# Turning the softmax by two DMA transposes, high part and low part apart

**Trace summary.** The page is one execution under the profiler, slowest core; times in us unless marked ns, Lnnn a source line. Parts: engine busy times, 40 slices in busy tenths (PEclk is TensorE's granted clock), DMA queues, the critical chain, the costliest instruction groups (busy, mean ns, idle before and its releaser), DMA issues.

```text
span 814.4 us, 12628 instructions
## 1 busy us (share of the span) xinstructions
PE 774.8 (95%) x4771; PEld 466.9 (57%) x4771; DVE 599.7 (74%) x1110; ACT 434.0 (53%) x941; POOL 242.9 (30%) x374
## 2 busy tenths in 40 slices
PE   9999999999999999999999999999999999941998
PEld 3446476666666666666666666665544444420445
DVE  5976467788777878767778777898777459989531
ACT  5545447555566655655655555555630019782920
POOL 0720323456334366343456434434300000000000
PEclk9999999999999999999999999999999999985999
DMA  9643145766546666555765547888772000000011
GB/s 319 138 137 117 39 90 133 169 130 156 104 105 159 154 140 145 102 130 122 177 139 137 127 98 136 157 180 150 140 119 46 1 0 1 1 0 0 27 39 39
DMA packets 212044, 87.59 MB, mean 108 GB/s; under 512 B 178832, under 2 KB 195472, under 8 KB 211984
## 3 DMA queue, kind: packets, MB, share of 16 engines
q1 hardware_dynamic: 211984, 86.79, 47.3%
HBM read 31.72 MB, written 10.75 MB: 52 GB/s over the span
## 4 chain that ended last, share of the span: by engine, by line
PE 79%; DVE 10%; DMA 4%; POOL 3%; ACT 2%; issue 1%; SPq 1%; ACTq 0%; DVEq 0%; POOLq 0%
PE bank L338 21%; PE bank L514 12%; PE bank L446 12%; PE bank L430 10%; PE bank L418 9%; PE bank L583 7%; PE bank L450 6%; DVE arena L777 3%; DVE stats L1127 1%; DVE arena L1117 1%; DMA arena<-arena 1%; POOL arena L1204 1%; ACT arena L591 1%; POOL arena L1160 1%; DMA arena<-in_ctx_t 1%
## 5 line engine op out<-in xcount | busy, mean ns | idle before, releaser
L338 PE MATMUL bank<-arena 128*128 128x256 f16 (+1 forms) x1872 | 260.1, 292 | 1.1 <-DVE arena L777 1.1
L338 PEld LDWEIGHTS bank<-arena 128*128 128x128 f16 x1872 | 182.9, 98 | 83.3 <-DVE arena L777 1.3
L1160 POOL TENSOR_SCALAR arena<-arena,rsum 128x256 f32<-128x256 f32 x256 | 133.8, 523 | 288.6 <-DVE rsum L836 274.4
L777 DVE SCALAR_TENSOR_TENSOR arena<-bank,arena 128x512 f16<-128x512 f32 x160 | 109.7, 689 | 113.1 <-ACT arena L591 112.9
L777 DVE SCALAR_TENSOR_TENSOR arena<-arena 128x512 f16<-128x512 f32 (+4 forms) x198 | 171.9, 882 | 19.8 <-ACT arena L591 18.9
L591 ACT ACTIVATE arena<-bank 128x512 f16<-128x512 f32 x160 | 94.7, 596 | 159.0 <-PE bank L430 98.9
L591 ACT ACTIVATE arena<-arena 128x512 f16<-128x512 f32 (+4 forms) x173 | 135.4, 807 | 48.8 <-POOL arena L1190 15.0
L634 ACT ACTIVATE arena<-bank,nmax 128x256 f32<-128x256 f32 x256 | 117.9, 472 | 47.6 <-DVE nmax L828 46.0
L446 PE MATMUL bank<-arena 128*128 128x512 f16 x512 | 121.0, 379 | 0.7 <-ACT arena L591 0.7
L514 PE MATMUL bank<-arena 128*128 128x512 f16 x507 | 109.8, 379 | 0.2 <-DVE stats L1058 0.2
L430 PE MATMUL bank<-arena 128*128 128x512 f16 x384 | 93.4, 379 | 2.5 <-DMA arena<-arena 2.5
(11 more groups left out here) (102 smaller groups left out, 503.8 us busy)
## 6 DMA issues: line engine op xcount, KB each, us to landing
arena<-in_w_units SPq DMA_DIRECT2D x33, 256.0 KB, 3.7
w_ready<-arena SPq DMA_DIRECT2D x33, 256.0 KB, 3.2
arena<-in_wq SPq DMA_DIRECT2D x32, 256.0 KB, 3.4
arena<-in_wo SPq DMA_DIRECT2D x32, 256.0 KB, 3.5
arena<-in_x SPq DMA_DIRECT2D x2, 1024.0 KB, 11.6
out<-arena SPq DMA_DIRECT2D x7, 256.0 KB, 2.0
arena<-arena SPq DMA_TRANSPOSE x72, 4.3
arena<-in_wk SPq DMA_DIRECT2D x4, 256.0 KB, 4.8
```

The source lines that it names most:

```text
L338: last = nc.tensor.matmul(bank, a(i, c), b(j, c), start=start and c == 0 and n == 0, stop=stop and c == chunks - 1 and n == 2)
L777: return nc.vector.scalar_tensor_tensor(out=dst, in0=src, scalar=scale, in1=part, op0=ALU.mult, op1=ALU.subtract)
L1160: done = nc.gpsimd.tensor_scalar(p_s[:, t % 2, :, hh, :], p_s[:, t % 2, :, hh, :], rsum[:, t % 2, hh:hh + 1], P_SCALE, ALU.mult, ALU.mult)
```

**Old kernel.**

| what | before |
|---|---|
| time of the profiled execution, us | 816.17 |
| its span, us | 814.4 |
| TensorE matmul busy, us | 774.8 (95%) |
| VectorE, ScalarE, GpSimd busy, us | 599.7, 434.0, 242.9 |
| TensorE busy in 370 to 490 us (of 120.00) | 120.00 |
| TensorE busy in 490 to 560 us (of 70.00) | 70.00 |
| TensorE busy in 560 to 600 us (of 40.00) | 36.78 |
| granted clock in these three stretches | 1.00, 1.00, 1.00 |
| DMA share in these three stretches | 0.61, 0.83, 0.64 |
| transposes within the core's memory (x72), median from issue to landing, us | 4.3 |

**Reference program.**

```python
hidden = concatenate([context, latents], axis=1)          # 128 + 128 positions
q = (latents @ Wq).reshape(b, q_len, 4, 8, 128)
k = (hidden @ Wk).reshape(b, 256, 4, 128)
v = (hidden @ Wv).reshape(b, 256, 4, 128)
attn = softmax(einsum('bqhgd,bkhd->bhgqk', q, k) * scale)
out = einsum('bhgqk,bkhd->bqhgd', attn, v).reshape(b, q_len, 4096)
x = x + out @ Wo
```

**Modification.** The one transpose of a step becomes two of 128 x 512. The first waits for ScalarE's high part, the second for VectorE's low part, and each has a semaphore of its own. The value product takes the four passes that read the turned high part first, and waits for the turned low part ahead of its last two.

```diff
+        pt_lo_loaded = [sem("pt_lo_loaded0"), sem("pt_lo_loaded1")]
...
             def turn_p(t):
 
+                sp.wait_ge(p_hi, t + 1)
+                sp.dma_start_transpose(pt_s[:, t % 2, 0].rearrange("p c (h t) -> p (c h) t", h=4),
+                                       p_16[:, t % 2, 0]).then_inc(pt_loaded[t % 2], 16)
                 sp.wait_ge(p_lo, t + 1)
-                sp.dma_start_transpose(pt_s[:, t % 2].rearrange("p r c (h t) -> p (r c h) t", h=4),
-                                       p_16[:, t % 2].rearrange("p r n -> p (r n)")).then_inc(pt_loaded[t % 2], 16)
+                sp.dma_start_transpose(pt_s[:, t % 2, 1].rearrange("p c (h t) -> p (c h) t", h=4),
+                                       p_16[:, t % 2, 1]).then_inc(pt_lo_loaded[t % 2], 16)
...
                 pe.wait_ge(pt_loaded[t % 2], 16 * (t // 2 + 1))
-                for c in range(2):
-                    for n, (i, r) in enumerate(((0, 0), (0, 1), (1, 0))):
+                for n, (i, r) in enumerate(((0, 0), (1, 0), (0, 1))):
+                    if n == 2:
+                        pe.wait_ge(pt_lo_loaded[t % 2], 16 * (t // 2 + 1))
+                    for c in range(2):
                         mm = nc.tensor.matmul(banks[OB][:, :], kv[:, g + 1, 2 + i, (c * B + b) * P:(c * B + b + 1) * P],
                                               pt_s[:, t % 2, r, c, :], start=c == 0 and n == 0, stop=c == 1 and n == 2)
```

**Forecast.** TensorE was taken to bound the attention steps. Minus 1 to 1.5 us of waits, plus 0.5 to 1 us of queue cost, gave about minus 0.4 us: 815.6 us, range 813.6 to 819.0 us.

**Outcome.** Run time stayed within half a per cent, down by 0.31%.

The kernel takes 814.14 us (median of 9 runs, 813.17 to 815.22) against 816.76 us before (9 runs, 815.93 to 817.34). The ratio is 0.9969, with a 95% interval of 0.9961 to 0.9977: 0.31% faster, about 2.6 us. The profiled execution took 814.1 us and has a span of 812.3 us.

A forecast was written before the change was run, and what follows sets the result against it.

The forecast's parts named there:

- The steady steps gain nothing: Steady attention steps: TensorE full, transpose in place some 4.6 us early, so issuing by half 1.2 us sooner gains nothing.
- The last steps gain: Last attention steps: three product waits on the transpose's landing make up 2.5 us; 1 to 1.5 us come back.
- four of six passes (about 1 us) can run before the low half is needed: Value product in the last steps: high half lands first, so about 1 us of passes overlaps the wait.
- The queue's cost of 0.5 to 1 us: SyncE's queue, last steps: one more issue per step pushes the second half back 0.2 to 1 us a step.
- The strongest way to a slower kernel: Steps fetching turned weights: a half costs nearly a whole, the queue bounds; four steps at about 1 us, 819.5 us.
- no change within 0.2%: Whole kernel: time stays within 0.2% of before; chance 0.52.
- a gain above that: Whole kernel: faster by over 0.2%; chance 0.22.

The follow-up runs named there:

- the kernel with the joint wait: Changed kernel, high half still issued early, but the product waits for both halves ahead of its first pass; 814.17 us, ratio 0.9973.

**Why the prediction was right, and where its sum was wrong.**

**The main cause.** The kernel is 0.31% faster (2.6 us of 816.8) because three waits of TensorE in the last steps of the attention, for the turned softmax, shrank from 2.5 to 0.5 us in all. They stood ahead of the value products of steps 59, 60 and 63, and were 0.76, 1.35 and 0.43 us long. With the split in the last 8 of 64 steps alone the kernel took 814.05 us, the same as with all steps split (814.14 us). With the high half's transpose held back until the low part was ready and the product made to wait for both halves, the waits came back (3.0 us) and the time with them, 816.63 us against 816.57 us before.

**The steady steps gain nothing: right.** The prediction put TensorE as the bound there, 120.00 us busy of 120.00, and the transpose some 4.6 us early. From the product of step 0 to that of step 58 the two traces need exactly the same 451.96 us. The product's six passes still take 1.46 us.

**The last steps gain: right in place, too small in size.** The forecast was 1 to 1.5 us back of the 2.5 us of waits; 2.0 us came back in the waits and 2.36 us in the stretch from the product of step 58 to the end of the attention (34.43 us before, 32.07 us after). The step that failed is the term "four of six passes (about 1 us) can run before the low half is needed". It counted only what TensorE can do meanwhile. The change has a second lever of nearly the same size: when the high half has gone out ahead, what is left to issue after VectorE's low pass is half a transpose, which lands in 3.0 us in place of 4.3 us.

Each lever was measured without the other, by the same stretch in one profiled execution. With the product waiting for both halves, so that the shorter landing alone works, 1.90 us stay; with the high half issued late, so that the overlap alone works, 1.85 us stay. The times of all runs put the first at 0.27% (0.17 to 0.38%) and the second at 0.17% (0.09 to 0.26%), so the two may be less alike than the traces show.

They do not add up, since there was too little to win. Two of the three waits were 0.76 and 0.43 us, less than either lever moves (1.0 and 1.3 us), and both are gone with either of them, but for 0.13 us within the product of step 59 when the high half is late (1.59 in place of 1.46 us). At step 60 either lever leaves a wait of 0.9 us and both together 0.46 us.

That landing grows less than in proportion to the size is also what the Trainium skill says. Its page "DMA: Bandwidth & Descriptors", section "Anatomy of one DMA — SWDGE (gpsimd) path", splits the time of a DMA issued from GpSimd into a fixed part for setup and completion and a part that grows with the bytes. The trace fits that form on SyncE's queue, as far as two sizes can tell: 4.3 us for 256 KB and 3.0 us for 128 KB. The same page, section "Rules for kernel authors", advises to "Issue the DMA early, do compute, wait on its semaphore late"; here the two halves of that advice were measured apart, 1.90 us for the early issue with its shorter remainder and 1.85 us for the late wait.

**The queue's cost of 0.5 to 1 us: it did not appear.** The prediction saw a queue almost without a gap in the last steps and let the extra issue push the low half back. A half costs 1.23 us to issue against 1.85 us for a whole (medians), so the issues of a softmax tile do grow by 0.6 us. But the high half's issue fell into VectorE's low pass of 1.23 us: at step 60 the low half was issued at 570.32 us, and the low pass had ended at 570.28 us. There was a gap before, too. The two weight loads ahead of the whole transpose of step 60 were issued by 570.21 us, and it went out at 570.86 us, when the low pass was over: the queue stood still for 0.65 us. With halves the gap grew, since the transpose ahead of these loads took 1.23 us to issue in place of 1.69 us, and the loads themselves 2.68 in place of 3.33 us. Why the loads were quicker is not shown. One low half did go out late, at 577.48 us, 1.5 us after its low pass, behind two loads, a store and its own high half; its product did not wait. Where nothing hides the second issue, a cost can be seen: with both halves issued after the low pass and the product waiting for both, the last steps took 34.88 us, 0.45 us more than the 34.43 us of before, in one profiled execution each.

**The strongest way to a slower kernel,** a queue that becomes what the steps wait for while the turned weights are fetched, did not happen. Most of those loads, the ones issued in steps 49 to 57, lie inside the 451.96 us that did not move, and from 490 to 560 us TensorE is busy 70.00 of 70.00 us as before.

**The time.** 815.6 us was forecast, 814.14 us measured, inside the range of 813.6 to 819.0 us. The likeliest case was no change within 0.2%, and a gain above that had a chance of 0.22; the gain of 0.31% is on the less likely side. That the time lies inside the range is in part luck. The forecast was a gain of 0.4 us (its terms, 1 to 1.5 us back and 0.5 to 1 us of cost, leave a gain of 0 to 1.0 us) and the range allowed 2.4 us, both from a time before of 815.98 us, the median of three runs. Nine runs gave 816.76 us. From there the same gains would give 816.4 us and a lower end of 814.4 us, and 814.14 us lies below it: the change brought 2.6 us. With the landing term counted and the queue's cost left out, the prediction's own numbers would have given a gain of up to the whole 2.5 us.

What stays open: the low half of step 60 took 5.1 us to land (within 4.7 us in the kernel with the joint wait) where the median is 3.0 us. The split did not bring this: before, the whole took 6.0 us there, where the median is 4.3 us. Two transposing weight loads were issued just ahead on the same queue and two just behind, which fits, but no kernel without these loads there was run. The DMA engines were not full in the last part of that wait. This is the windows view of after for most of a microsecond before the last two passes start at 575.47 us, with the DMA share and GB/s at its end:

```profile
574.20:575.10 0.90, 0.81 (x4) 0.19 (x2) 0.32 (x1) 0.90 (x3) 0.00 (x0) 1.00 0.07 8
```

**What to carry to other kernels.**

Before splitting a transfer, sum the waits that name it, and see where they stand: here 2.5 us, all in the last 5 of 64 steps. That sum was a good measure of what could be won, though no strict bound: 2.0 us less waiting gave 2.36 us, and the 58 steps before gave nothing. Where the parts become ready one after the other, count both things the split does: the consumer can start on the first part, and the transfer that is left after the last producer is shorter. Check whether the extra issue falls into time in which the queue only waited. With neither the early issue nor the late wait the split brought nothing here, 816.63 us against 816.57 us.

**What was not expected of the hardware.**

In these traces the issue of a transpose on SyncE's queue does not halve with its size, nor does the landing. These are the lines of the low halves in the trace of after, from the view of one source line: the duration of the issue (ns, min/median/max), and the landing.

```profile
L273 SPq DMA_TRANSPOSE arena<-arena x64: 1231/1232/1834, 100.0 to 586.9; - x64
...
DMA to landing us min/median/max: 3.0/3.0/5.1
```

Before, the same two were 1316/1852/3112 ns and 4.2/4.3/6.0 us for the whole tile.

A wait of TensorE for a DMA held its weight load as well. In before's wait of 0.76 us the product and its first weight load both start at 570.16 us; in after, without a wait, the weight load starts at 568.50 us and the product at 568.71 us. From the product ahead to this one it is 6.69 us before (563.47 to 570.16 us) and 5.77 us after (562.94 to 568.71 us), so 0.92 us went with a wait listed as 0.76 us. The late weight load fits the 0.16 us between them; it was not tested apart.
